# A two-layer graph network with 32 batches: the order of work within a pipeline slot is turned round on every engine

## The edit

TensorE's slot is reordered, and the lists of the other engines with it. At the end of the run a series of 18 transposes on TensorE is taken out, and the last context product waits for its operands pass by pass.

```diff
 # TensorE
             def slot(s):
                 prev = s.shift(-1)
-                project(s, 0)
-                project(s, 1)
+                for c in range(NH):
+                    project(s, c)
                 if is_first(s):
                     transpose_lin(0, range(NH))
                 else:
                     context(prev)
-                project(s, 2)
-                linear(s, 0)
+                scores(s, 0)
+                scores(s, 1)
                 if s.first_quad and 1 <= s.phase <= NH:
                     transpose_lin(1, (s.phase - 1,))
+                linear(s, 0)
                 linear(s, 1)
-                scores(s, 0)
-                scores(s, 1)
             def last():
-                for _ in range(WARM_LAST):
-                    nc.tensor.transpose(spare[:, 0:P], ident[:, :], ident[:, :])
                 context_bank_free(LAST)
                 for j in range(NS):
-                    pe.wait_ge(p_lo_ready, LAST.done(NS, j + 1))
-                    for i in range(NS):
-                        context_part(LAST, i, j)
+                    for a, b in PASSES:
+                        if (a, b) == ("hi", "hi"):
+                            pe.wait_ge(p_hi_ready, LAST.done(NS, j + 1))
+                            pe.wait_ge(hl_hi_ready, LAST.done(NS, j + 1))
+                        elif a == "lo":
+                            pe.wait_ge(p_lo_ready, LAST.done(NS, j + 1))
+                        else:
+                            pe.wait_ge(hl_lo_ready, LAST.done(NS, j + 1))
+                        for i in range(NS):
+                            context_step(LAST, i, j, a, b)
 # ScalarE
             def take_h(s):
                 act.wait_ge(h_t_ready, s.done(1, 0))
-                act.wait_ge(score_done, s.done(NS, -NS))
+                act.wait_ge(hl_done, s.done(NS, -NS))
             def slot(s):
                 prev, before, nxt = s.shift(-1), s.shift(-2), s.shift(1)
                 if exists(prev):
-                    exponent(prev, 1)
-                take_g(s, 0)
+                    take_hl(prev, 1)
                 if outputs(before):
                     rectify(before)
-                take_g(s, 1)
-                if exists(nxt):
+                take_g(s, 0)
+                if exists(nxt) and not is_first(s):
                     take_h(nxt)
-                if s.layer == 0:
+                if s.layer == 0 and not is_first(s):
                     copy_mask(s)
-                take_g(s, 2)
+                take_g(s, 1)
+                take_g(s, 2)
+                if outputs(before):
+                    finish(before)
                 if exists(prev):
                     if prev.layer == 0:
                         normalise(prev)
                     else:
                         scale(prev)
-                take_hl(s, 0)
-                take_hl(s, 1)
-                if outputs(before):
-                    finish(before)
                 exponent(s, 0)
+                exponent(s, 1)
+                if not is_first(s):
+                    take_hl(s, 0)
 # VectorE
             def slot(s):
                 if exists(prev):
-                    mask_scores(prev, 1)
+                    add_bias(prev, 1)
                     weigh(prev)
                 if s.layer == 0 and not is_first(s):
                     transpose_adj(s)
                 split_g(s, 0)
-                if exists(nxt):
+                if exists(nxt) and not is_first(s):
                     transpose_h(nxt)
                 split_g(s, 1)
-                if exists(prev):
-                    measure_context(prev)
-                    if prev.layer == 1:
-                        centre(prev)
-                    norm_scalars(prev)
                 if outputs(before):
                     measure(before)
                 split_g(s, 2)
                 if outputs(before):
                     out_variance(before)
-                add_bias(s, 0)
-                if exists(nxt) and not outputs(before):
+                if exists(nxt):
                     split_h(nxt)
-                add_bias(s, 1)
+                if exists(prev):
+                    measure_context(prev)
+                    if prev.layer == 1:
+                        centre(prev)
+                    norm_scalars(prev)
                 if outputs(before):
                     out_scalars(before)
-                if exists(nxt) and outputs(before):
-                    split_h(nxt)
                 mask_scores(s, 0)
+                mask_scores(s, 1)
+                if not is_first(s):
+                    add_bias(s, 0)
 # GpSimd
             def slot(s):
+                if exists(prev):
+                    split_hl(prev, 1)
                 ...
-                for i in range(NS):
-                    split_hl(s, i)
+                if not is_last(s):
+                    split_hl(s, 0)
```

More of the change, by code:

```diff
@@ L77, in build @@
     WARM_MORE = 3
-    WARM_LAST = 18
     TILE = 32
@@ L280, in summed @@
         def summed(s):
-            return s.fixed and s.quad == LAST.quad and LAST.phase - 2 <= s.phase < LAST.phase
+            return s.fixed and s.quad == LAST.quad and s.phase == LAST.phase - 1
         def is_last(s):
@@ L380, in slot @@
                     load_residual(third.shift(PHASES))
+                if outputs(before):
+                    store(before)
                 if exists(prev) and prev.layer == 0:
                     write_z(prev)
-                if outputs(before):
-                    store(before)
             def last():
@@ L460, in context_bank_free @@
                 before = s.shift(-1)
-                pe.wait_ge(hl_lo_ready, s.done(NS, NS))
                 if exists(before):
@@ L464, in context_bank_free, with context_step @@
                     pe.wait_ge(normed_ready if before.layer == 0 else centred_ready, before.done_layer(NS, NS))
[L466 to L472, removed]
+            def context_step(s, i, j, a, b):
+                wide = HL if b == "hi" else H
+                last = nc.tensor.matmul(ctx_ps[:, i, 0:wide], pt[a][:, j, i * P:(i + 1) * P], hl[b][:, j, 0:wide],
+                                        start=(j == 0 and a == b), stop=(j == NS - 1 and b == "lo"))
+                if j == NS - 1 and b == "lo":
                     last.then_inc(ctx_done, 1)
@@ L476, in context @@
                 context_bank_free(s)
+                pe.wait_ge(hl_lo_ready, s.done(NS, NS))
                 pe.wait_ge(p_lo_ready, s.done(NS, NS))
@@ L479, in context @@
                     for j in range(NS):
-                        context_part(s, i, j)
+                        for a, b in PASSES:
+                            context_step(s, i, j, a, b)
             def slot(s):
                 prev = s.shift(-1)
-                project(s, 0)
-                project(s, 1)
+                for c in range(NH):
+                    project(s, c)
                 if is_first(s):
@@ L613, in sum_block @@
                 at = s.stream, slice(i, i + 1)
-                n = (s.phase - LAST.phase + 2) * NS + i + 1
+                n = i + 1
                 yi = zy[:, s.stream, i, :]
@@ L625, in sum_block @@
                                      accum_out=squares[:, at[0], at[1]]).then_inc(squares_ready, 1)
-            def last_slot(s):
-                prev, before = s.shift(-1), s.shift(-2)
-                exponent(prev, 1)
-                take_g(s, 0)
-                rectify(before)
-                take_g(s, 1)
-                sum_block(before, 0)
-                take_g(s, 2)
-                scale(prev)
-                take_hl(s, 0)
-                take_hl(s, 1)
-                sum_block(before, 1)
-                exponent(s, 0)
             def slot(s):
-                if is_last(s):
-                    return last_slot(s)
                 prev, before, nxt = s.shift(-1), s.shift(-2), s.shift(1)
                 if exists(prev):
-                    exponent(prev, 1)
-                take_g(s, 0)
+                    take_hl(prev, 1)
                 if outputs(before):
                     rectify(before)
-                if is_first(s):
-                    take_lin(0, range(NH))
-                take_g(s, 1)
-                if exists(nxt):
+                take_g(s, 0)
+                if exists(nxt) and not is_first(s):
                     if s.first_quad and nxt.phase == STREAMS:
@@ L656, in slot @@
                     take_h(nxt)
-                if s.layer == 0:
+                if s.layer == 0 and not is_first(s):
+                    copy_mask(s)
+                take_g(s, 1)
+                take_g(s, 2)
+                if is_first(s):
+                    take_lin(0, range(NH))
+                    take_h(nxt)
+                    take_hl(s, 0)
                     copy_mask(s)
@@ L660, in slot @@
                     take_w(1, s.phase - 1)
-                take_g(s, 2)
-                if s.first_quad and 1 <= s.phase <= NH:
```

(91 more changed lines are left out.)

## What the kernel has to compute

```python
B, S, H, L = (32, 256, 384, 2)
adj_tri = jnp.triu(adj, k=1); diag_mask = jnp.triu(adj, k=0) - adj_tri
h = x
for l in range(L):
    m_left = jnp.einsum('bsh,oh->bso', h, W_left[l])
    m_right = jnp.einsum('bsh,oh->bso', h, W_right[l])
    u_left = jnp.einsum('bih,bjh->bij', h, m_left) / temper
    u_right = jnp.einsum('bih,bjh->bij', h, m_right) / temper
    u = u_left * adj_tri + u_left * diag_mask + u_right * jnp.swapaxes(adj_tri, 1, 2)
    delta_exp_u = jnp.exp(u) * adj
    attention = delta_exp_u / (jnp.sum(delta_exp_u, axis=2, keepdims=True) + 1e-10)
    h_lin = jnp.einsum('bsh,oh->bso', h, W_lin[l]) + b_lin[l]
    h = jax.nn.relu(_layer_norm(jnp.matmul(attention, h_lin), ln_a[l], ln_b[l]))
return _layernorm(x + h)
```

## Where the time went without the edit

| | before |
|---|---|
| time, median of 3 runs | 963.68 us (963.48 to 965.35) |
| profiled execution: its own time, its span | 963.81 us, 962.1 us |
| TensorE busy | 948.7 us, 99% of the span |
| VectorE, ScalarE, GpSimd busy | 766.3, 523.6, 391.9 us (80%, 54%, 41%) |
| mean granted TensorE clock | 0.997 of full |
| waits of TensorE on other engines, whole span | 1.4 + 1.0 + 0.3 us, three waits |
| TensorE busy in the last 17.1 us of the span | 6.18 us |

### Its profile

The page is one execution under the profiler, slowest core; times in us unless marked ns, Lnnn a source line. Parts: engine busy times, 40 slices in busy tenths (PEclk is TensorE's granted clock), DMA queues, the critical chain, the costliest instruction groups (busy, mean ns, idle before and its releaser), DMA issues.

```text
span 962.1 us, 18762 instructions
## 1 busy us (share of the span) xinstructions
PE 948.7 (99%) x6589; PEld 947.2 (98%) x6589; DVE 766.3 (80%) x1689; ACT 523.6 (54%) x1089; POOL 391.9 (41%) x422
## 2 busy tenths in 40 slices
PE   8999999999999999999999999999999999999995
PEld 8999999999999999999999999999999999999995
DVE  5887887778977788767897688877888778986787
ACT  4555555546545455455554565554655555554554
POOL 2223464235632355323563245622555315552252
PEclk9999999999999999999999999999999999999998
DMA  8753245233451335513444224532255332462101
GB/s 181 187 116 72 61 105 133 50 72 72 105 131 41 73 72 109 133 51 55 95 101 118 66 40 105 137 73 66 39 107 144 80 60 51 99 157 64 40 18 49
DMA packets 305453, 84.85 MB, mean 88 GB/s; under 512 B 268240, under 2 KB 305360, under 8 KB 305360
## 3 DMA queue, kind: packets, MB, share of 16 engines
q1 hardware_dynamic: 304016, 82.87, 38.2%
q10 hardware_dynamic: 1344, 0.79, 0.3%
HBM read 58.46 MB, written 25.17 MB: 87 GB/s over the span
## 4 chain that ended last, share of the span: by engine, by line
PE 97%; SPq 1%; DVE 1%; issue 0%; DMA 0%; POOL 0%; POOLq 0%; ACT 0%; DVEq 0%
PE proj L432 41%; PE proj L443 21%; PE score L454 21%; PE ctx_ps L469 14%; SPq L300 1%; DMA adj_tiles<-in_adj 0%; SPq L322 0%; SPq L345 0%; DVE stats L801 0%; POOL out_inv L987 0%; DVE masked L764 0%; PE spare L406 0%; SPq L327 0%; DVE zy L812 0%; POOLq L84 0%
## 5 line engine op out<-in xcount | busy, mean ns | idle before, releaser
L568 ACT CAST g_hi<-proj 128x512 fp32r<-128x512 f32 x192 | 112.8, 588 | 162.9 <-PE proj L432 162.9
L992 POOL TENSOR_TENSOR hl_lo<-hl_full,hl_hi 128x384 fp32r<-128x384 f32 x126 | 151.0, 1211 | 95.4 <-ACT hl_hi L573 95.4
L432 PE MATMUL proj<-ht_hi,wr_hi 128*128 128x256 f32 x576 | 161.2, 281 | 0.0
L432 PE MATMUL proj<-ht_hi,wr_lo 128*128 128x256 f32 x576 | 161.0, 280 | 0.0
L432 PE MATMUL proj<-ht_lo,wl_hi 128*128 128x256 f32 x576 | 160.8, 280 | 0.0
L432 PE MATMUL proj<-ht_lo,wr_hi 128*128 128x256 f32 x576 | 160.7, 280 | 0.0
L432 PE MATMUL proj<-ht_hi,wl_hi 128*128 128x256 f32 x576 | 160.6, 279 | 0.0
L432 PE MATMUL proj<-ht_hi,wl_lo 128*128 128x256 f32 x576 | 160.6, 279 | 0.0
L749 DVE TENSOR_TENSOR g_lo<-proj,g_hi 128x512 fp32r<-128x512 f32 x192 | 129.7, 675 | 14.0 <-ACT g_hi L568 13.0
L443 PE MATMUL proj<-wt_hi,ht_hi 128*128 128x384 f32 x384 | 128.9, 336 | 1.0 <-DVE g_lo L749 1.0
L454 PE MATMUL score<-g_lo,ht_hi 128*128 128x384 f32 x384 | 129.3, 337 | 0.0
(11 more groups left out here) (107 smaller groups left out, 2324.7 us busy)
## 6 DMA issues: line engine op xcount, KB each, us to landing
x_res<-in_x SPq DMA_DIRECT2D x32, 384.0 KB, 4.0
z_rows<-zy SPq DMA_DIRECT2D x32, 384.0 KB, 2.4
tiles<-z_rows SPq DMA_DIRECT2D x128, 96.0 KB, 3.1
tiles<-in_x SPq DMA_DIRECT2D x124, 96.0 KB, 3.3
out<-zy SPq DMA_DIRECT2D x31, 384.0 KB, 2.7
adj_tiles<-in_adj SPq DMA_DIRECT2D x128, 64.0 KB, 2.8
adj_stage<-in_adj SPq DMA_DIRECT2D x32, 256.0 KB, 3.3
w_stage<-in_L_gnn_W_lin SPq DMA_DIRECT2D x2, 576.0 KB, 6.5
```

The lines of the kernel that those rows point to most:

```text
L432: last = nc.tensor.matmul(proj[c][:, at:at + S], w[a][:, s.layer, k, c, :], ht[b][:, s.half, k, :], start=(step == 0), stop=(step == len(s ...
L568: nc.scalar.copy(g["hi"][:, c, :], proj[c][:, :]).then_inc(g_hi_ready, 1)
L992: nc.gpsimd.tensor_tensor(hl["lo"][:, i, 0:H], hl_full[:, i, :], hl["hi"][:, i, 0:H].bitcast(F32), ALU.subtract).then_inc(hl_lo_ready, 1)
```

## Timing with the edit

Slower: a run takes 16.0% more time than it did.

| | before | after |
|---|---|---|
| time, median | 964.51 us (4 runs; 963.48 to 965.38) | 1118.60 us (4 runs; 1118.0 to 1119.16) |
| ratio, 95% interval | | 1.1598 (1.1584 to 1.1613) |
| profiled execution: its time, its span | 963.81, 962.1 us | 1118.0, 1116.3 us |
| TensorE busy; the rest of the span | 948.7; 13.4 us | 993.3; 123.0 us |
| mean granted TensorE clock | 0.997 | 0.970 |

The span grew by 154.2 us: TensorE stood idle for 109.6 us more and was busy for 44.6 us more. Both parts need an explanation, since the useful products are the same.

The account below looks back on a forecast made before the run. TensorE was taken to bound the kernel, hardly waiting in its 14.65 us slot. The sum was 963.7 us plus 98 us of stalls minus 3 us at the end, about 1058 us, range 1025 to 1085.

Parts of the forecast that it names:

- That TensorE would wait before the scores, and why: Before each slot's scores: they need g's last split 8.3 us after the slot's start, but it comes later, behind h's preparation.
- 9.8 had been forecast: VectorE's last split of g, counted from the slot's start: ends at about 9.8 us, a stall of 1.5 us.
- What a wait costs: Stalls before the scores, summed as idle time: 12.2 us per quad of eight slots, 98 us for eight quads.
- The weighing at 2.0 us: VectorE's weighing, between adding the bias and splitting g block 0: taken as 2.0 us.
- the 1.6 forecast: Stall before the scores with a next slot in layer 0, whose three casts take some 1.1 us: 0.5 to 1.6 us.
- The gain of 3 us at the end: End of the run: the linear layer now covers masking and exponent of the last scores, gaining about 3 us.
- That nothing absorbs the stall: All slots: the chain begins anew at each slot's start, so no stall is absorbed.
- The remark that VectorE's list leaves no room: VectorE after the last split of g: its remaining list of some 6.5 us leaves no room to recover.

## Afterwards

### Why the prediction was wrong: the wait was found, but it was priced at its idle time alone, and the weighing at its old duration

The change made the kernel 154 us slower (964.5 to 1118.6 us), and the main cause is the order of ScalarE's and VectorE's lists against TensorE's new deadline. With the linear layer moved to the end, TensorE wants the scores 2.1 us after the last projection instead of 3.1 us, and 8.5 us after the slot's first projection instead of 11.5 us. But ScalarE first prepares the next slot's input (three casts, or six activations of 0.49 us) and copies a mask, and only then casts blocks 1 and 2 of g. TensorE stood for 102.7 us before the scores, in 63 waits. With only this preparation put behind the casts on ScalarE, and its low part put later on VectorE, the wait was 0.4 us and the kernel took 977.7 us.

- **That TensorE would wait before the scores, and why.** Right. The chain ran in the order that the forecast counted: bias, weighing, first split, transpose of h, preparation of h, two casts, two splits. In the slots without output work and without the adjacency the last split ended 9.85 us after the slot's start (497.65 against 487.80) where 9.8 had been forecast.
- **What a wait costs.** This is the step that failed: the sum took a wait at its idle time and put everything else at nothing. The idle time itself was forecast well, at 12.2 us for a quad of eight slots and 98 us in all; the trace shows 12.5 and 102.7 us. But a quad took 136.8 us (479.86 to 616.69) where eight slots of 14.65 us are 117.2. Of the 19.6 us more, 12.5 are idle, three half-clock stretches are 4.3, and 2.8 are left, some 0.35 for each slot. A slot with a wait of 1.27 us took 16.27 us, and without waits a slot of the new order took 14.73 us (with the next input prepared behind the casts), so 0.27 us go with the wait beside its idle time; the other 0.08 us come with the new order. Over the run these terms are an estimate of 17 us beside the waits (63 x 0.27), 25 us of half clock and 5 us of the new order (64 x 0.08). With 5 us more of waits before the scores than forecast, 5 us of waits for the bias and 4 us at the end (3 not gained, 1 lost), they make up about the 60 us between 1058 and 1118.6 us.
- **The weighing at 2.0 us.** The weighing is VectorE's product with the adjacency, cast and low part. Its price was wrong as well, and hidden in the sum by a second error. That duration came from the kernel before, where GpSimd stood still meanwhile. In the new order GpSimd's split of hl runs at the same time, and the weighing takes 3.1 us in the mean, 2.8 us in the slot shown and 4.0 us in some slots with output work (555.40 to 559.36). There the stall was 2.45 us instead of the 1.6 forecast. With GpSimd's splits of hl put behind the weighing, and nothing else, the kernel took 1053.0 us, 65.6 us less. That is 5 us from the forecast of 1058, but by luck: with the weighing at 2.2 us in the mean (2.0 us in most slots) TensorE waited only 58.7 us before the scores, where 98 had been forecast for 2.0 us. In the slots for which 9.8 us had been forecast the last split then ended 9.4 us after the slot's start, so the rest of the chain had been counted too long, and the costs beside the idle time made up for it. That the 98 us came near the 102.7 us of the changed kernel is luck of the same kind, a weighing too short and a rest too long.
- **The clock.** It was not in the sum. Behind the longest waits TensorE was granted half clock for some 3 us, in seventeen slots, which took 25 us longer for it. With the gaps filled by transposes no slot ran at half clock and the kernel took 1104.0 us, so the clock is worth about 15 us net: the slots behind had waited some 10 us less. Part of it goes away with the shorter weighing too (mean clock 0.988 there, four half-clock slots), so the two are not to be added.
- **The gain of 3 us at the end.** The linear layer was to cover the masks and exponents of the last scores. The gain did not come. From the last matmul of the last slot to the end of the span it took 15.2 us before and 16.2 us after. The linear layer does cover the masks, but VectorE reaches them late, and ScalarE puts `finish` and `scale` ahead of the exponents. The chain in order of time, after (start us, us, what), shows this, with the two products with the adjacency at 1.68 us together, where they took 0.42 us each before, while GpSimd works beside them:

```profile
1097.58 0.39 ACT zy L595
1097.97 0.11 issue
1098.08 0.60 ACT zy L595
1098.69 0.31 ACT expd L580
1099.00 0.02 issue
1099.02 0.34 DVE expd L772
1099.37 0.09 issue
1099.48 1.22 DVE expd L772
```

- **That nothing absorbs the stall.** Right for the idle time; of the lost clock some 10 of 25 us were absorbed by shorter waits. The remark that VectorE's list leaves no room was right in one direction: with the preparation of h moved behind the casts on ScalarE alone, VectorE waited for 73.0 us on the preparation of h, and TensorE for 48.4 us at the next slot's start. The kernel took 1035.6 us, 83 us less than changed, where moving it on both engines gave 141. A move on VectorE alone was not run.

What the new order of TensorE itself costs is small: with the next input prepared behind the casts of g and GpSimd's splits of hl behind the weighing the kernel took 974.8 us, 11.6 us above the kernel before. 6.2 us of that are waits for the bias in the first quad, where the next projection now follows the linear layer directly. The remainder is spread over the steady slots (some 14.7 us each against 14.65) and the end, and why such a slot is longer stays open.

### What to carry to other kernels

When an operation is moved on the bounding engine, count the time between the last producer and the consumer anew, and put on every other engine what this deadline needs ahead of what only the next slot needs. A duration taken from the old trace can be relied on only while the same engines run beside it: look at what GpSimd does in the new position before pricing a VectorE copy or an operation with two SBUF inputs. And a wait on a TensorE that is otherwise always busy costs more than its length: here a quad with 12.5 us of waits was 19.6 us longer.

### What the runs showed of the hardware

- A VectorE cast from fp32 in SBUF (128x512) took 427 ns in the mean alone and 1100 ns with a GpSimd operation beside it; the product with the adjacency and the low part, both with two SBUF inputs, went from 693 to 936 and 900 ns. Moving GpSimd's work brought the cast back to exactly 427 ns.
- TensorE had been busy throughout, and yet of 27 waits of 2.26 to 2.56 us before the scores 17 were followed by a granted clock of 0.50 (1.2 GHz) for about 3 us, and 10 were not, waits of 2.46 and 2.52 us among them. Behind waits of 1.6 us or less the scores never ran at half clock. With the shorter weighing, 4 of 8 waits of 1.88 us were followed by half clock.
- Every wait before the scores cost about 0.27 us beside its idle time: the first matmul of the scores takes until the next one 0.29 us instead of 0.17 (497.70 to 497.99), and the last one ahead of the wait runs out alone (0.34 us, where the next one otherwise starts 0.17 us behind it).
